# Taking the class sums and the class similarities of TensorE in turns in a clustering and 1x1 convolution kernel

## The edit

In full steps (not the first 35, not those that open an image) the waits for `mask` and `x_lo` of block i-1 are moved ahead of the similarities. Then one sum product of block i-1 and one similarity product of block i, two instructions in the trace, are issued in turns, eight times. The last sum and the last similarity signal as before. The operations, their operands and their number stay the same; the order of the sums within `sum_bank` stays the same too.

```diff
@@ -557,23 +557,27 @@
             last.then_inc(s_setup_pe, 1)
             pe.wait_ge(s_setup_dve, 8)
 
-            def add_to_sums(n, first):
-                pe.wait_ge(s_mask, done(n))
-                pe.wait_ge(s_lo, done(n))
-                for t in range(T):
-                    nc.tensor.matmul(sum_ps, mask[:, t, :], x_hi[:, t, :], start=(first and t == 0), stop=False,
-                                     skip_group_check=True)
-                    last = nc.tensor.matmul(sum_ps[:, 0:C], mask[:, t, :], x_lo[:, t, :], start=False, stop=False,
-                                            skip_group_check=True)
-                last.then_inc(s_sum, 1)
+            def add_to_sums(first, t, part):
+                return nc.tensor.matmul(sum_ps if part is x_hi else sum_ps[:, 0:C], mask[:, t, :], part[:, t, :],
+                                        start=(first and t == 0 and part is x_hi), stop=False, skip_group_check=True)
+
+            def before_sums(b, j, u):
+
+                i = nth(b, j, u)
+                first = isinstance(j, int) and j == 0 and u == 1
+                if first and behind(b, j, u, BLOCKS):
+                    pe.wait_ge(s_centre, b)
+                pe.wait_ge(s_mask, done(i - 1))
+                pe.wait_ge(s_lo, done(i - 1))
+                return first
 
             def sums(b, j, u):
-                i = nth(b, j, u)
                 if live(b, j, u, 1):
-                    first = isinstance(j, int) and j == 0 and u == 1
-                    if first and behind(b, j, u, BLOCKS):
-                        pe.wait_ge(s_centre, b)
-                    add_to_sums(i - 1, first)
+                    first = before_sums(b, j, u)
+                    for t in range(T):
+                        for part in (x_hi, x_lo):
+                            last = add_to_sums(first, t, part)
+                    last.then_inc(s_sum, 1)
 
             def pick(b, j, u):
 
@@ -628,10 +632,18 @@
                     lag = 2 if alone(b, j, u) else 1
                     if behind(b, j, u, lag):
                         pe.wait_ge(s_found, done(i - lag))
+
+                    turned = not alone(b, j, u) and not closes(b, j, u)
+                    if turned:
+                        first = before_sums(b, j, u)
                     for t in range(T):
-                        for k in range(KC):
+                        for k, part in enumerate((x_hi, x_lo)):
+                            if turned:
+                                added = add_to_sums(first, t, part)
                             last = nc.tensor.matmul(sim_of(b, j, u)[:, t, :], stage_of(b, u)[:, k, t * P:(t + 1) * P], class_t[:, k, :],
                                                     start=(k == 0), stop=(k == KC - 1))
+                    if turned:
+                        added.then_inc(s_sum, 1)
                     last.then_inc(s_sim, 1)
                 if opens(b, j, u):
                     pe.wait_ge(s_in, 32)
@@ -639,8 +651,6 @@
                         for o in range(OC):
                             last = nc.tensor.transpose(w_ps[:, k, o * P:(o + 1) * P], w_in[:, o, k * P:(k + 1) * P], ident[:, :])
                     last.then_inc(s_setup_pe, 1)
-                if not alone(b, j, u) and not closes(b, j, u):
-                    sums(b, j, u)
                 if live(b, j, u, 0):
 
                     lag = 2 if alone(b, j, u) else 1
```

## The computation

```python
N = centroids.shape[0]
sim = einsum('bchw,nc->bnhw', l2_normalize(features, axis=1), l2_normalize(centroids, axis=1))
idx = argmax(sim, axis=1)
mask = one_hot(idx, N, axis=1)
sum_x = einsum('bnhw,bchw->bnc', mask, features)
count = sum(mask, axis=(2, 3))[:, :, None]
cent = sum_x / maximum(count, 1.0)
delta = einsum('bnhw,bnc->bchw', mask, cent) - features
alpha = exp(-mean(square(delta), axis=1, keepdims=True))
x = features + alpha * delta
out = relu(einsum('bchw,oc->bohw', x, fc_w[:, :, 0, 0]) + fc_b[None, :, None, None])
```

## Baseline

| what | value |
|---|---|
| time, median of 3 runs | 3811.75 us (3808.35 to 3813.41) |
| the profiled execution: its time, its span | 3812.82 us, 3811.0 us |
| TensorE products busy | 3768.6 us, 99% |
| TensorE weight loads busy (beside the products) | 3431.7 us, 90% |
| VectorE busy | 3636.3 us, 95% |
| ScalarE busy | 3134.6 us, 82% |
| GpSimd busy | 2235.2 us, 59% |
| granted TensorE clock, mean | 0.998 of full speed |
| PE busy, VectorE busy in the stretch from 400 to 3600 us | 3198.80 us, 3108.71 us of 3200 |

### One profiled run, no edit

The page is one execution under the profiler, slowest core; times in us unless marked ns, Lnnn a source line. Parts: engine busy times, 40 slices in busy tenths (PEclk is TensorE's granted clock), DMA queues, the critical chain, the costliest instruction groups (busy, mean ns, idle before and its releaser), DMA issues.

```text
span 3811.0 us, 95152 instructions
## 1 busy us (share of the span) xinstructions
PE 3768.6 (99%) x26742; PEld 3431.7 (90%) x26742; DVE 3636.3 (95%) x9299; ACT 3134.6 (82%) x8259; POOL 2235.2 (59%) x2539
## 2 busy tenths in 40 slices
PE   9899999999999999999999999999999999999988
PEld 9899999999999999999999999999999999999966
DVE  7899999999999999999999999999999999999987
ACT  5688888888888888888888888888888888888888
POOL 0465666656666565666656666566665656656554
PEclk9999999999999999999999999999999999999999
DMA  5566766667666666666667666676666666666654
GB/s 152 158 217 207 222 216 218 218 211 222 215 216 215 214 220 216 217 218 215 219 206 226 215 216 218 210 223 217 218 218 211 221 215 216 215 214 221 215 168 164
DMA packets 376728, 803.24 MB, mean 211 GB/s; under 512 B 49200, under 2 KB 49792, under 8 KB 376704
## 3 DMA queue, kind: packets, MB, share of 16 engines
q1 hardware_dynamic: 279168, 537.28, 46.1%
q0 software_dynamic: 97536, 265.68, 20.3%
HBM read 533.02 MB, written 269.75 MB: 211 GB/s over the span
## 4 chain that ended last, share of the span: by engine, by line
PE 91%; ACT 2%; DVE 2%; issue 1%; DMA 0%; DVEq 0%; POOL 0%; ACTq 0%; POOLq 0%
PE conv_ps L668 23%; PE sim_bank L633 22%; PE conv_ps L673 12%; PE yt_ps L621 11%; PE xt_ps L651 11%; PE sum_bank L564 6%; PE sum_bank L566 6%; ACT square L406 1%; DVE blend L531 1%; ACT y_hi L389 1%; DVE found L513 0%; DMA blend<-centre_table,rows 0%; ACT alpha L411 0%; DVE top L509 0%; ACT result L381 0%
## 5 line engine op out<-in xcount | busy, mean ns | idle before, releaser
L351 POOL DMA_INDIRECT blend<-centre_table,rows x1923 | 1882.2, 979 | 551.8 <-issue 529.0
L633 PE MATMUL sim_bank<-class_t,stage 128*128 128x80 f32 x7792 | 934.1, 273 | 0.9 <-DVE class_t L457 0.5
L633 PEld LDWEIGHTS sim_bank<-class_t,stage 128*128 128x128 f32 x7792 | 911.8, 192 | 1.9 <-issue 0.8
L531 DVE SCALAR_TENSOR_TENSOR blend<-blend,alpha,image 128x256 f32<-128x256 f32 x2048 | 856.8, 476 | 17.6 <-ACT alpha L411 17.6
L668 PE MATMUL conv_ps<-y_hi,w_hi 128*128 128x512 f32 x2048 | 858.4, 419 | 9.1 <-ACT y_hi L389 9.1
L406 ACT ACTIVATE square<-blend 128x256 bf16<-128x256 f32 x2048 | 831.1, 427 | 14.8 <-DVE blend L487 13.6
L381 ACT ACTIVATE result<-conv_ps,bias 128x512 f32<-128x512 f32 x1024 | 648.6, 685 | 231.6 <-PE conv_ps L673 231.5
L668 PE MATMUL conv_ps<-y_hi,w_lo 128*128 128x512 f32 x2048 | 810.1, 396 | 0.0
L423 ACT ACTIVATE image<-xt_ps 128x1024 f32 (+1 forms) x495 | 508.1, 1026 | 339.6 <-PE xt_ps L651 338.1
L497 DVE TENSOR_TENSOR y_lo<-yt_ps,y_hi 128x512 fp32r<-128x512 f32 x1024 | 658.8, 685 | 12.7 <-ACT y_hi L389 12.6
L472 DVE TENSOR_TENSOR x_lo<-xt_ps,x_hi 128x1024 fp32r<-128x1024 f32 x495 | 606.0, 1224 | 35.0 <-ACT x_hi L427 14.2
(11 more groups left out here) (81 smaller groups left out, 4031.7 us busy)
## 6 DMA issues: line engine op xcount, KB each, us to landing
out_dram<-result SPq DMA_DIRECT2D x512, 512.0 KB
stage<-in_x_dram SPq DMA_DIRECT2D x496, 512.0 KB, 4.7
blend<-centre_table,rows POOLq DMA_INDIRECT x1923, 3.6
blend<-in_x_dram SPq DMA_DIRECT2D x16, 512.0 KB, 3.7
blend<-centre_table,index POOLq DMA_INDIRECT x93, 2.8
centre_table<-centre POOLq DMA_DIRECT2D x16, 80.0 KB, 2.0
blend<-in_L_conv_fc_w_dram SPq DMA_DIRECT2D x1, 256.0 KB, 4.2
blend<-in_L_conv_centroids_dram SPq DMA_DIRECT2D x1, 80.0 KB, 2.0
```

The source lines that it names most:

```text
L351: pool.indirect_dma_start(blend[:, u, t, :], None, table, bass.IndirectOffsetOnAxis(place[:, t:t + 1], 0)).then_inc(s_gather[u], 16)
L531: last = nc.vector.scalar_tensor_tensor(blend[:, slot, t], blend[:, slot, t], alpha[:, u % 2, t:t + 1], place[:, t], ALU.mult, ALU.add)
L633: last = nc.tensor.matmul(sim_of(b, j, u)[:, t, :], stage_of(b, u)[:, k, t * P:(t + 1) * P], class_t[:, k, :], start=(k == 0), stop=(k == ...
```

## On the chip

Change in run time: +4.3%.

The changed kernel took 3974.77 us (median of 4 runs, 3974.26 to 3976.23) against 3812.58 us before (median of 4 runs): a ratio of 1.0429, 95% interval 1.0416 to 1.0441, 162 us slower.

What follows compares the result with a forecast made beforehand. TensorE was taken to set the pace at 7.27 us a step; the new loop, 1.23 + 2.35 + 0.20 + 3.57 + about 0.1 = 7.45 us, adds 83 us over about 463 steps, less a little: 3885 us, 8 in 10 between 3795 and 3990.

Steps and rivals of the forecast that it cites:

- What bounds the kernel: Full steps: TensorE sets the pace at 7.27 us a step, with VectorE close behind at 7.05 us.
- What the turns save: Similarities and sums on TensorE: each sum hides a load, about 40 ns in each of 8 turns, 2.70 to 2.35 us.
- That the saving turns into a wait: TensorE's first similarity waits for VectorE's x_lo of the block before; the new loop takes 7.45 us a step against 7.27.
- The signals of the loop: Hand-offs between VectorE and TensorE: about 0.1 us for two, estimated from gaps of 0.04 to 0.05 us between neighbours.
- The sum: Whole kernel: 7.45 us a step against 7.27, 83 us more over about 463 full steps, less a little: about 3885 us.
- `top` to the next `x_lo`: VectorE's part of the loop, from top to the next x_lo: 3.57 us a step.
- the tail of the last similarity: End of TensorE's mixed stretch: the tail of its last product, 0.20 us (1.91 less 1.71).
- The deduction for image starts: Taken off the 83 us of added time: a little, where image starts delay both orders.
- The fast case: Sum and similarity loads both hide fully: stretch about 2.0 us, loop 7.1 us, about 3735 us; chance of faster 0.19.
- the case of no hiding: Turns on TensorE hide no load: stretch 2.70 us, step 7.8 us, kernel about 4050 us; no separate chance given.

## Afterwards

### Why the direction was right and the size was less than half of what came

The main cause: the change closed a loop between VectorE and TensorE, and this loop, 7.61 us a step, is longer than the 7.27 us of TensorE's own work that set the pace before. With the four `x_hi` sums put first and the wait for `x_lo` moved to the fifth of the eight turns, the turns kept, the kernel took 3826.4 us instead of 3974.8; with the changed order kept instruction by instruction and `x_lo` neither waited for nor read by the sums, it took 3827.0 us; both keep the wait for `mask` ahead of the turns. So about 146 of the 162 us (each kernel against the kernel before, timed beside it: 3810.19 us for these, 3812.58 us for the change) need the wait for `x_lo` ahead of the turns. It does that harm only together with the late last similarity: with the same wait but all similarities ahead of all sums, the kernel took 3849.6 us. Wait alone +39 us, turns without the wait +16 us, both +162 us.

- **What bounds the kernel.** Said: TensorE, with VectorE close behind, 7.27 against 7.05 us a step. Right: TensorE's products were busy 3198.80 of 3200 us. With 0.22 us of slack in VectorE's step, a change that makes each engine wait for the other had little room.
- **What the turns save.** Said: loading sets the pace of the similarities, a sum between them hides a load, and that saves about 40 ns in each of 8 turns: a mixed stretch (sums and similarities in turns) of 2.35 us, where the two took 2.70 one after the other. The stretch shrank, to 2.45 us: 31 ns a turn. This term was too favourable by 0.10 us, and no row had given the 40 ns; no run varied the loads alone, so that loading sets the pace was not shown. In the kernel before, the weight loads of the similarities follow one another at 107 ns; the Trainium skill, page "TensorE: Matmul & The Clock Gate", section "LDWEIGHTS (loading the stationary operand)", says that a load takes its columns over 1.2 in nanoseconds, 107 for 128 columns, and the trace agrees with that as the pitch, while one load's record lasts 192 ns. By the same rule two such loads and one of 80 columns would make 280 ns a turn, an estimate; the trace shows 301 (2.11 us from the first sum to the eighth), so by that rule the loads are not all that a turn consists of.
- **That the saving turns into a wait.** Said: the first product of the stretch waits for `x_lo`, which VectorE makes only after its blend, and `top` waits for the last similarity. Right: VectorE's wait ahead of `top` went from 6.4 to 198.9 us in 3200 us of the trace, and without the wait for `x_lo` and the read of it the pause ahead of the first sum was gone (0.85 us from the start of the transposes instead of 1.23).
- **The signals of the loop.** Said: about 0.1 us for two. From the end of the last similarity to `top` it is 0.04, as estimated, but from the end of `x_lo` to the first sum it is 0.15: together 0.19. The estimate took gaps between other neighbours and used them for a pair that had not met in the rows. The Trainium skill, page "Perfetto Trace Analysis", section "Per-instruction lifecycle: what the profiler-reported window actually captures", says that a slice of the profile leaves out the wait for a semaphore and the time in which it arrives; the trace agrees: the 0.34 us ahead of the first sum's load lie between two weight loads and in the record of neither, and the kernel that does not wait for `x_lo` shows that they were a wait.
- **The sum.** Said: a loop of 7.45 us a step, which is 83 us more in 463 steps, less about 10 for the image starts, so 73 us slower: 3885 us. Measured: 7.61 us and 162 us slower. The 0.16 us between 7.45 and 7.61 are 0.10 from the stretch, 0.09 from the signals, 0.02 from `top` to the next `x_lo`, less 0.05 for shorter terms (the tail of the last similarity 0.16 instead of 0.20, `x_lo` 1.22 instead of 1.23). The steps that failed are two sizes, not the mechanism: the saving of a turn (40 ns said, 31 measured) and the signals (0.1 us said, 0.19 measured). The loop was off by 2%, but what counts is how far it stands above 7.27: 0.34 instead of 0.18, which nearly doubles the loss (0.34 x 463 = 157 us). The deduction for image starts does not show in the 162 us either.
- **The other ways out.** The fast case, loads fully hidden, a stretch of 2.0 us and 3735 us, did not come: the stretch was 2.45. Nor did the case of no hiding, a stretch of 2.70 and about 4050 us. The time lay inside the range of 3795 to 3990 us, near its upper end.

### What to carry to other kernels

When two engines feed each other in every step, add up the closed loop for the new order before counting what an engine saves: here a stretch of TensorE's work became 0.25 us shorter and the step grew by 0.34. Taking two groups of work in turns in one instruction stream can make both start with the later input and end with the later end (here the similarities began to wait for `x_lo` and ended after 2.61 us instead of 1.91), so ask who delivers that input, and who waits for that end. When the loop and the old bound lie within some per cent of each other, the forecast is their difference: give each hand-off its own duration from a row of that very pair, or widen the range.

### What the runs showed of the hardware that was not expected

A pause that the trace calls "issue" was a wait: ahead of the weight load of the first sum 141.0 us of idle in 3200 us stood as issue (the rows of the products name `x_lo` for 7.3 us, in 13 steps of 420), and in the kernel that neither waits for `x_lo` nor reads it the first sum follows the transposes at 0.85 us instead of 1.23. The hand-off from VectorE's `x_lo` to the first product of TensorE took 0.15 us from end to start (0.12 to its weight load), and 0.16 where a similarity came first (3006.57 after an end at 3005.18 + 1.23), while VectorE's blend to TensorE's transposes took 0.06 in the changed kernel (2005.80 + 1.67 = 2007.47 to 2007.53). TensorE's busy share as products hardly shows the waiting: 96% in the changed kernel against 99%, while the weight loads fell from 90 to 82%. The Trainium skill, page "Perfetto Trace Analysis", section "Identifying the Most-Contended Engine", advises to judge how near TensorE is to its peak by its arithmetic rate against that peak and by the busy share of its weight loads, and not by that of its products. The fall of that share here is partly waiting and partly the turns themselves, since with the wait moved to the fifth turn, the turns kept, it is 85% at 3826.4 us.
